# Setup, projection and attention of an adaLN transformer block in one instruction block, with 44 score maxima taken during the projection

## The chip, the core and the metric

The kernel runs on one core of a Trainium2 chip. The metric is the device time of one execution in microseconds (us), median of three runs for the kernel before. The engines are PE (TensorE, matmuls), DVE (VectorE), ACT (ScalarE), POOL (GpSimd) and SP (SyncE, which here only issues DMAs). Each runs its own instruction stream in order, and they meet at semaphores.

## The reference, cut to what matters

One transformer block over 4 batches of 1024 tokens with 256 features: adaptive layer norm, differential attention with 16 heads (32 query and key heads of 8 features), then a mixture of 8 experts. The change touches only the part up to the attention's outputs:

```
mod = (silu(c) @ wmod).reshape(4, 6, 1, 256)      # sa, ca, ga, sb, cb, gb
h = layernorm(x) * (1 + ca) + sa
q, k, v = h @ Wq.T, h @ Wk.T, h @ Wv.T
scores = (q * 8 ** -0.5) @ k.T                      # 32 heads, 1024 x 1024 each
attn_w = softmax(scores)
attn = (attn_w[even heads] - lam * attn_w[odd heads]) @ v
```

## The kernel before

The program is five blocks one after the other: `setup`, `project`, `attend`, `route`, `experts`. Between two blocks every engine waits for the others.

**setup** (L141 to L260) loads the four 256x256 weights and transposes them on PE (L208), computes the six modulation vectors on PE (L214) and DVE (L253 to L260) and writes them to memory (`mod_rows`, L187). POOL fills the key buffers `a_k` with ones (L199).

**project** (L263 to L480) handles the tokens in 8 blocks of 512 (batch `it`, half `r`). For each block DVE takes mean and variance (`norm`, L391 to L397), POOL the reciprocal root (L371), and DVE normalizes (L400) and applies the modulation, which SP has broadcast from `mod_rows` (L402, L405). PE transposes the result (L431), ACT keeps it (L460). PE then makes two query and two key tiles of 128x512 (L440, 8 matmuls of 512 columns for each pair) and the values (L447). Each query or key value is stored as three bf16 parts whose sum is the fp32 value: ACT writes a copy and the first part (L468, L469), DVE the remainder and the second part (L417, L418), POOL the third (L379). SP stores the parts (L342) and the values (L346).

**attend** (L483 to L690) works on 32 quads (4 query-key heads, 2 value heads). A quad has 16 units: a unit is one tile of 128 keys against one half of 512 queries. SP gathers a quad with 37 DMAs (`load_quad`, L129 to L138) into one of 4 buffers. For every unit, PE makes four score tiles (`score`, L603), ACT takes the exponentials (L690), and PE, two units later, multiplies them with the values (`product`, L616). Ahead of that each row of scores needs its maximum: an *item* is 128 queries of one head against all 1024 keys, two matmuls into one of two PSUM tiles `a_mps` (`max_half`, L583) and one DVE reduction (L658). A quad has 32 items, a half has 16. When a half's 16 columns of maxima are there, PE turns them (`turn`, L595), ACT keeps them (L668), POOL splits them in three parts (L563 to L569) and SP writes them as three extra query rows (`place`, six DMAs, L530), so that the score matmul subtracts the maximum itself. The first score of a half waits for its placed rows.

The order is written out by hand. PE's own stream in attention is:

```
for i in range(HALF):                # 16 items, then turn(0)
    ...
for i in range(HALF, HALF + AHEAD):  # 8 more items
    ...
for w in range(UNITS * QUADS):       # 512 units
    i = 2 * w + HALF + AHEAD
    ... score, max_half, score, max_half, product, score, max_half, score, max_half, product
```

SP's stream: quad 0 is loaded inside the projection's last batch, quads 1 to 3 at the start of `attend`, with `place(0)` and `place(1)` between them, then the 4 MB of expert weights `w1s` in eight DMAs (L541), then per quad the output store, the placings and the load of a later quad. `turn(m)` stands at unit 4 of a half (TURN_UNIT), for the half after.

## Time and profile before

| | us |
|---|---|
| median of 3 runs | 2023.96 (2023.92 to 2027.3) |
| the profiled execution | 2023.46 |
| its span | 2021.7 |
| PE busy | 1733.8 (86%) |
| DVE busy | 1638.7 (81%) |
| ACT busy | 1383.8 (68%) |
| POOL busy | 338.7 (17%) |
| mean granted TensorE clock | 0.924 of full speed |

The shares are averages over stages with different limits. Setup, projection and the first maxima fill the first tenth of the span, attention the next six tenths, the routing and the experts the rest. A row of a timeline gives the start, the length, the engine, the line and the tiles of one or several like instructions (x4), and in brackets how long the engine had been idle and what released it. Instructions of one engine overlap by a little, so that twelve in 6.60 us don't take 12 times the length of one.

### The profile page before, as it was taken

The page shows a single profiled execution, that of the slowest core. Times are in us where ns is not written, and L with a number is a line of the kernel's source. Part 1 is how long each engine was busy: PE and PEld are TensorE (multiplying, and loading weights), DVE is VectorE, ACT ScalarE, POOL GpSimd, SP SyncE. Part 2 cuts the span into 40 slices and gives each one's busy share as a digit, 9 for nine tenths or more (in the row PEclk, how much of TensorE's full clock was granted, in tenths as well). Part 3 has the DMA queues.
Part 4 walks back from the last instruction along what each step waited for, and adds up shares of the span by engine and source line. Part 5 has one row for each costly group of instructions (what it writes and reads, how often), then busy time and mean ns, then how long its engine had stood idle before and what let it go on. Part 6 is the DMA issues. An engine that isn't in the chain of part 4 may idle for free. (4 is left out here: it accounts for less than half of the span.)

```text
span 2021.7 us, 42101 instructions
## 1 busy us (share of the span) xinstructions
PE 1733.8 (86%) x15380; PEld 741.3 (37%) x15381; DVE 1638.7 (81%) x2374; ACT 1383.8 (68%) x2645; POOL 338.7 (17%) x559
## 2 busy tenths in 40 slices
PE   3987899999999999999999999999466547999991
PEld 1551122222222222222222222222355536888881
DVE  5887799999999999999999999994588753444446
ACT  1441799999999999999999999999122214444440
POOL 3440011011011011011011011000033331222220
PEclk7995899999999999999999999999766658999996
DMA  3663311111111111111111111100844212222217
GB/s 110 226 208 89 118 38 49 44 38 49 44 39 48 44 39 49 43 41 47 44 40 48 44 40 48 44 12 12 289 152 154 71 66 66 62 63 65 64 55 255
DMA packets 121748, 154.55 MB, mean 76 GB/s; under 512 B 25951, under 2 KB 87524, under 8 KB 121576
## 3 DMA queue, kind: packets, MB, share of 16 engines
q1 hardware_dynamic: 110824, 131.19, 20.4%
q0 software_dynamic: 6528, 16.89, 2.4%
q10 hardware_dynamic: 4224, 4.19, 0.6%
q8 instruction: 106, 1.74, 0.4%
q14 instruction: 66, 0.54, 0.1%
HBM read 91.37 MB, written 61.09 MB: 75 GB/s over the span
## 5 line engine op out<-in xcount | busy, mean ns | idle before, releaser
L658 DVE TENSOR_REDUCE a_negmax<-a_mps 128x1 f32<-128x1024 f32 x1024 | 1175.5, 1217 | 64.4 <-PE a_mps L583 64.4
L690 ACT ACTIVATE a_p<-a_eps 128x512 f32<-128x512 f32 x2048 | 1105.0, 598 | 79.1 <-PE a_eps L603 64.0
L616 PE MATMUL a_ops<-a_p,a_v 128*32 128x256 f32 x8192 | 656.5, 392 | 18.6 <-ACT a_oT L676 18.6
L583 PE MATMUL a_mps<-a_k,a_q 48*128 48x512 bf16 x2048 | 646.9, 390 | 18.0 <-PEq L269 12.9
L603 PE MATMUL a_eps<-a_q,a_k 51*128 51x512 bf16 x2048 | 639.1, 385 | 24.7 <-DMA a_q<-a_mparts 21.1
L616 PEld LDWEIGHTS a_ops<-a_p,a_v 128*32 128x32 f32 x8192 | 163.7, 108 | 427.6 <-issue 246.9
L603 PEld LDWEIGHTS a_eps<-a_q,a_k 51*128 51x128 bf16 x2048 | 127.5, 94 | 480.1 <-ACT a_p L690 398.3
L563 POOL TENSOR_TENSOR a_mparts<-a_mrow,a_unit 16x128 bf16<-16x128 f32 x64 | 28.6, 447 | 1106.0 <-ACT a_mrow L668 1106.0
L1302 DVE TENSOR_SCALAR e_relu<-e_hps 128x512 f32<-128x512 f32 x73 | 50.5, 692 | 143.5 <-PE e_hps L1234 143.5
L1234 PE MATMUL e_hps<-e_xT,e_w 128*128 128x128 f32 x1168 | 148.7, 281 | 14.4 <-issue 13.2
L1234 PEld LDWEIGHTS e_hps<-e_xT,e_w 128*128 128x128 f32 x1168 | 137.6, 194 | 37.1 <-issue 33.0
L583 PEld LDWEIGHTS a_mps<-a_k,a_q 48*128 48x128 bf16 x2048 | 127.3, 94 | 40.0 <-DVE a_negmax L658 26.3
L1243 PE MATMUL e_yps<-w2s,e_hT 128*128 x576 | 136.3, 380 | 0.8 <-ACT e_hT L1287 0.8
L1263 ACT ACTIVATE e_xT<-e_xps 128x256 f32<-128x256 f32 x74 | 28.3, 383 | 124.9 <-PE e_xps L1223 124.9
L1243 PEld LDWEIGHTS e_yps<-w2s,e_hT 128*128 128x128 f32 x576 | 103.9, 190 | 12.1 <-issue 1.0
L1270 ACT ACTIVATE e_w<-w1s 128x1024 f32 x74 | 77.4, 1047 | 38.5 <-POOLq L1178 38.5
L1183 POOL DMA_INDIRECT y_pairs<-e_y,e_dest x72 | 71.5, 994 | 37.1 <-issue 36.6
L1287 ACT ACTIVATE e_hT<-e_relu 128x512 f32<-128x512 f32 x72 | 44.7, 621 | 32.2 <-issue 32.2
L846 POOL DMA_INDIRECT x_rows<-m_h,m_pos x64 | 63.4, 990 | 18.4 <-issue 17.1
L936 ACT ACTIVATE m_tmp<-m_tmp 128x1024 f32<-128x1024 f32 x8 | 8.5, 1057 | 72.3 <-DVE m_tmp L1028 72.3
L869 PE MATMUL m_big<-ident,m_o 128*128 128x128 f32 x256 | 41.5, 327 | 18.2 <-DMA m_o<-o_quads 15.3
L1327 DVE TENSOR_SCALAR e_y<-e_yps,e_wgt 128x256 f32<-128x256 f32 x72 | 34.8, 484 | 26.6 <-PE e_yps L1243 26.6
(188 smaller groups left out, 1215.9 us busy)
## 6 DMA issues: line engine op xcount, KB each, us to landing
o_quads<-a_oT SPq DMA_DIRECT2D x32, 512.0 KB, 2.6
m_o<-o_quads SPq DMA_DIRECT2D x8, 2048.0 KB, 9.9
a_k<-k_parts SPq DMA_DIRECT2D x384, 32.0 KB
a_q<-q_parts SPq DMA_DIRECT2D x768, 16.0 KB
e_x<-x_rows SPq DMA_DIRECT2D x76, 129.5 KB, 2.0
v_quads<-p_vaug SPq DMA_DIRECT2D x8, 1024.0 KB, 5.4
a_v<-v_quads SPq DMA_DIRECT2D x32, 256.0 KB
c_yk<-y_pairs SPq DMA_DIRECT2D x8, 1024.0 KB, 7.9
```

The lines of the kernel that those rows point to most:

```text
L583: last = pe.matmul(mps[i % 2][:, hlf * BLK:(hlf + 1) * BLK], qs[q % NBUF][rows, t // TT, j, t % TT * P:(t % TT + 1) * P], ks[q % NBUF][row ...
L603: pe.matmul(eps[e % 3][:], ks[q % NBUF][rows, f // 2, u % ST * P:(u % ST + 1) * P], qs[q % NBUF][rows, u // ST, f // 2, :], start=True, st ...
L616: last = pe.matmul(ops[32 * f:32 * f + VW, cols], vs[q % NBUF][:, i, (f // 2) * VW:(f // 2 + 1) * VW], probs[u % NPROB][:, f, cols], start ...
L658: dve.tensor_reduce(negmax[m % 2][:, col:col + 1], mps[i % 2][:], AX.X, ALU.max, negate=True).then_inc(mtaken[i % 2], 1)
L690: act.activation(probs[w % NPROB][:, f, :], eps[e % 3][:], ACT.Exp).then_inc(edone, 1)
L846: pool.indirect_dma_start(out=g["xg"], out_offset=bass.IndirectOffsetOnAxis(ap=pos[r][:, k * TT + t:k * TT + t + 1], axis=0), in_=h2[r][:, ...
L1183: pool.indirect_dma_start(out=g["yg"], out_offset=bass.IndirectOffsetOnAxis(ap=dest[s][:, 0:1], axis=0), in_=ys[s][:], in_offset=None, bou ...
L1234: last = pe.matmul(hps[q][:, m * P:(m + 1) * P], w1t[q][:, ce, m * P:(m + 1) * P], xT[q][:, ce, :], start=(ce == 0), stop=(ce == CE - 1))
L1243: last = pe.matmul(yps[q][:, 0:E], hT[q][:, m, :], g["w2s"][:, bass.ds(e, 1), m, :].rearrange("p a e -> p (a e)"), start=(m == 0), stop=(m ...
L1270: act.activation(w1t[q][:].rearrange("p c h -> p (c h)"), g["w1s"][:, bass.ds(e, 1)].rearrange("p a c h -> p (a c h)"), ACT.Copy).then_inc ...
L1287: act.activation(hT[q][:].rearrange("p c t -> p (c t)"), rl[q][:].rearrange("p c t -> p (c t)"), ACT.Square).then_inc(hT_ready[q], 1)
L1302: dve.tensor_scalar(rl[q][:].rearrange("p c t -> p (c t)"), hps[q][:], 0.0, None, ALU.max).then_inc(relu_done[q], 1)
```

## The change

The three blocks `setup`, `project` and `attend` become one, `front`, with no barrier inside. `route` and `experts` stay as they are.

- **Modulation**: the two vectors that the projection needs are computed on PE directly in turned form (`modT`, features on partitions). ACT applies them as scale and bias when it takes the turned rows out of PSUM (`keep_hT`). DVE's three passes over a block (L400, L402, L405) go; ACT normalizes (`normalize`, four instructions of 128x256 with scale and bias from tiles). The full six vectors are computed after block 0.
- **Splitting in three parts**: the remainder moves from DVE to POOL (`residue`), the second part from DVE to ACT (`second_part`), the third stays on POOL (`last_part`).
- **PSUM**: one ring of four banks serves turned rows, queries, keys and values in a fixed sequence of 66 slots; PE may fill a slot when the one four before it has been kept.
- **Maxima**: 44 items are made during blocks 4 to 7, 11 in each, after each ring slot's matmuls on PE, and taken by DVE. In the attention loop a unit has two items, none in 10 evenly spread units, and none from unit 500 on. Six tiles `negmax` instead of two.
- **Loads**: `x` for block n+3 is issued when block n+1 has been normalized, ahead of block n's stores. Quads 0 to 3 are loaded after the stores of blocks 1 to 4. `place(0)` is issued after block 6, `place(1)` and then `w1s` after block 7.
- Some of setup's tiles lie in the buffers of the exponentials.

```diff
-FIRST_TURN = 1
+EARLY = 44
+IDLE_UNITS = 10
+NMAX = 6
...
-            setup(nc, top, sb, pb, sem, locals())
-            project(nc, sb, pb, sem, locals())
-            attend(nc, sb, pb, sem, locals())
+            front(nc, top, sb, pb, sem, locals())
...
+def front(nc, top, sb, pb, sem, g):
...
+        negmax = [sb(c, f"a_negmax{r}", [P, HALF]) for r in range(NMAX)]
+        mps = [pb(c, f"a_mps{r}", [P, T]) for r in range(2)]
+        ring = [pb(c, f"a_ring{r}", [P, BLK]) for r in range(4)]
+        eps, ops = ring[0:3], ring[3]
...
+        def slot_hT(n, ce):
+            return ce if n == 0 else 2 + 8 * (n - 1) + 4 + ce
+        def slot_qk(n, i):
+            return 2 + 8 * n + i + (n == BLOCKS - 1)
+        def slot_v(n, a):
+            return 2 + 8 * n + (6 if n + 1 < BLOCKS else 5) + a
+        FIRST_TURN = slot_v(BLOCKS - 2, 1) + 1
...
+        def early_items(n, k):
+            per, first = EARLY // 4, (n - 4) * (EARLY // 4)
+            return range(first + k * per // 6, first + (k + 1) * per // 6) if n >= 4 else ()
+        def items_by(w):
+            return min(EARLY + 2 * (w - (w * IDLE_UNITS + ALL_UNITS // 2) // ALL_UNITS), QUADS * ITEMS)
...
+            load_x(0)
+            wmv = g["wmod"].rearrange("(c p) n -> p c n", p=P)
+            sp.dma_start(wm[:, :, 0:2 * E], wmv[:, :, 0:2 * E]).then_inc(modT_in, 16)
+            load_w("wq")
+            load_w("wk")
+            load_w("wv")
+            load_x(1)
+            load_w("wo")
+            sp.dma_start(wm[:, :, 2 * E:6 * E], wmv[:, :, 2 * E:6 * E]).then_inc(mod_in, 16)
+            load_small()
+            sp.wait_ge(xn_ready, 1)
+            load_x(2)
+            for n in range(BLOCKS):
+                if n + 3 < BLOCKS:
+                    sp.wait_ge(xn_ready, n + 2)
+                    load_x(n + 3)
+                store_block(n)
+                if n == 2:
+                    sp.wait_ge(mod_ready, 1)
+                    sp.dma_start(g["modd"], mod[:]).then_inc(mod_out, 16)
+                if n == 1:
+                    sp.wait_ge(ks_ones, NBUF)
+                    for r in range(2):
+                        sp.wait_ge(stored[r], STORES)
+                if 1 <= n <= NBUF:
+                    load_quad(sp, g, n - 1, n - 1)
+                if n == BLOCKS - 2:
+                    place(0)
+            place(1)
+            for r in range(2):
+                sp.wait_ge(stored[r], STORES * B)
...
+            def residue(j):
+                pool.wait_ge(kept, slot_qk(j // 4, j % 4) + 1)
+                if j > 1:
+                    pool.wait_ge(part2, j - 1)
+                pool.tensor_tensor(res[j % 2][:], qf[:, j % 4, :], parts[j // 4 % 2][:, j % 4, 0, :], ALU.subtract).then_inc(resid, 1)
+            def last_part(j):
+                pool.wait_ge(part1, j + 1)
+                pool.tensor_tensor(parts[j // 4 % 2][:, j % 4, 2, :], res[j % 2][:], parts[j // 4 % 2][:, j % 4, 1, :], ALU.subtract).then_inc(part2, 1)
...
+            root(0)
+            for r in range(2):
+                pool.memset(vaug[r][:], 0.0).then_inc(g_step, 1)
+            pool.wait_ge(g_step, 2)
+            for r in range(2):
+                pool.memset(vaug[r][:].rearrange("p q t (h c) -> p (q t h) c", h=2)[:, :, 16:17], 1.0).then_inc(v_init, 1)
+            pool.memset(unit[:], 1.0).then_inc(mstep, 1)
+            pool.wait_ge(mstep, 1)
+            root(1)
+            for r in range(NBUF):
+                pool.memset(ks[r][:], 1.0).then_inc(ks_ones, 1)
+            for n in range(BLOCKS):
+                for i in range(4):
+                    j = 4 * n + i
+                    residue(j)
+                    if j:
+                        last_part(j - 1)
+                    if i == 1 and n + 2 < BLOCKS:
+                        root(n + 2)
+                if n == BLOCKS - 1:
+                    last_part(4 * BLOCKS - 1)
+                if n == BLOCKS - 2:
+                    split(0)
...
+            def fill(s):
+                if s < 3:
+                    pe.wait_ge(w_kept, s + 1)
+                elif s > 3:
+                    pe.wait_ge(kept, s - 3)
+                return ring[s % 4]
...
+            def early(n, k):
+                for i in early_items(n, k):
+                    for hlf in range(2):
+                        max_half(i, hlf)
...
+            turn_w(2)
+            turn_w(3)
+            turn_x(0)
+            for n in range(BLOCKS):
+                pe.wait_ge(kept, slot_hT(n, 1) + 1)
+                for i in range(4):
+                    w, to = wT["wq" if i < 2 else "wk"], fill(slot_qk(n, i))
+                    for ce in range(CE):
+                        last = pe.matmul(to[:], w[:, ce, (i % 2) * P:(i % 2 + 1) * P], hT[n % 2][:, ce, :], start=(ce == 0), stop=(ce == CE - 1))
+                    last.then_inc(filled, 1)
+                    early(n, i)
+                if n + 1 < BLOCKS:
+                    turn_x(n + 1)
+                for a in range(2):
+                    to = fill(slot_v(n, a))
+                    for t in range(2 * a, 2 * a + 2):
+                        for ce in range(CE):
+                            last = pe.matmul(to[:, t % 2 * E:(t % 2 + 1) * E], hT[n % 2][:, ce, t * P:(t + 1) * P], wT["wv"][:, ce, :], start=(ce == 0), stop=(ce == CE - 1))
+                    last.then_inc(filled, 1)
+                    early(n, 4 + a)
+                if n == 0:
+                    pe.wait_ge(mod_in, 16)
+                    pe.wait_ge(w_kept, 4)
+                    for k in range(3):
+                        for ce in range(CE):
+                            last = pe.matmul(mps[k // 2][0:B, k % 2 * 512:(k % 2 + 1) * 512], sT[:, ce, :], wm[:, ce, k * 512:(k + 1) * 512], start=(ce == 0), stop=(ce == CE - 1))
+                    last.then_inc(mod_ps, 1)
+                if n == BLOCKS - 2:
+                    turn_max(0, fill(FIRST_TURN)).then_inc(filled, 1)
...
+                items = range(items_by(w), items_by(w + 1))
...
+                for k in range(6):
+                    if k == 1 and n + 2 < BLOCKS:
+                        norm(n + 2)
+                    if k == 4 and n + 2 < BLOCKS:
+                        shifts(n + 2)
+                    for i in early_items(n, k):
+                        take(i)
+            for i in range(EARLY, QUADS * ITEMS):
+                take(i)
...
+            def normalize(n):
+                r = n % 2
+                act.wait_ge(shift_ready, n + 1)
+                for t in range(TT):
+                    last = act.activation(xn[r][:, t, :], xs[r][:, t, :], ACT.Identity, bias=shift[r][:, t:t + 1], scale=rstd[r][:, t:t + 1])
+                last.then_inc(xn_ready, 1)
+            def keep_hT(n):
+                for ce in range(CE):
+                    s = slot_hT(n, ce)
+                    act.wait_ge(filled, s + 1)
+                    act.activation(hT[n % 2][:, ce, :], ring[s % 4][:], ACT.Identity, bias=modT[:, 0, ce, n // 2:n // 2 + 1],
+                                   scale=modT[:, 1, ce, n // 2:n // 2 + 1]).then_inc(kept, 1)
...
+            def second_part(j):
+                act.wait_ge(resid, j + 1)
+                act.activation(parts[j // 4 % 2][:, j % 4, 1, :], res[j % 2][:], ACT.Copy).then_inc(part1, 1)
...
+                if n > 1:
+                    act.wait_ge(stored[n % 2], STORES * (n // 2))
+                for i in range(4):
+                    keep_qk(n, i)
+                    if i:
+                        second_part(4 * n + i - 1)
+                if n + 1 < BLOCKS:
+                    keep_hT(n + 1)
+                second_part(4 * n + 3)
+                keep_v(n)
+                if n + 2 < BLOCKS:
+                    normalize(n + 2)
```

POOL's stream in one projection block. Before (parts are numbered by block parity, res by turn):

```order
L371 TENSOR_TENSOR p_rstd<-p_vare,neg_half 128x4
L378 REGISTER_ALU
L379 TENSOR_TENSOR p_parts1<-p_res0,p_parts1 128x512
L378 REGISTER_ALU
L379 TENSOR_TENSOR p_parts1<-p_res1,p_parts1 128x512
```

Now, for the same block (block 1):

```order
L346 TENSOR_TENSOR p_res0<-p_qf,p_parts1 128x512
L350 TENSOR_TENSOR p_parts0<-p_res1,p_parts0 128x512
L346 TENSOR_TENSOR p_res1<-p_qf,p_parts1 128x512
L350 TENSOR_TENSOR p_parts1<-p_res0,p_parts1 128x512
L340 TENSOR_TENSOR p_rstd1<-p_vare1,neg_half 128x4
L346 TENSOR_TENSOR p_res0<-p_qf,p_parts1 128x512
L350 TENSOR_TENSOR p_parts1<-p_res1,p_parts1 128x512
L346 TENSOR_TENSOR p_res1<-p_qf,p_parts1 128x512
L350 TENSOR_TENSOR p_parts1<-p_res0,p_parts1 128x512
```

POOL had four subtractions and a root in a block, it now has eight and a root, and the root of the block after next stands behind the first two remainders.

SP's stream from the last quad's load to the first quad of attention. Before:

```order
L530 DMA a_q<-a_mparts 1x8x128 x6
...
L135 DMA a_k<-k_parts 8x2x1024
L137 DMA a_q<-q_parts 8x2x512 x2
L138 DMA a_v<-v_quads 128x512
L541 DMA w1s<-in_L_ffn_w 128x2x512 x8
L530 DMA a_q<-a_mparts 1x8x128 x6
L534 DMA o_quads<-a_oT 128x1024
```

Now:

```order
L136 DMA a_v<-v_quads 128x512
L263 DMA q_parts<-p_parts 128x3x512 x2
L263 DMA k_parts<-p_parts 128x3x512 x2
L266 DMA v_quads<-p_vaug 128x8x256
...
L275 DMA a_q<-a_mparts 1x8x128 x6
L315 DMA w1s<-in_L_ffn_w 128x2x512 x8
L275 DMA a_q<-a_mparts 1x8x128 x6
L279 DMA o_quads<-a_oT 128x1024
```

The load of quad 3 (L135 to L138) stood between `place(1)` and `w1s`; now it is behind the stores of block 4, and `w1s` follows `place(1)` at once.

## Rows read from the trace of the kernel before

**Rows 1.** Windows; start:end, length, busy PE PEld DVE ACT POOL, PEclk, DMA share, GB/s

```profile
70.00:85.00 15.00, 12.66 (x44) 7.38 (x43) 12.75 (x25) 7.29 (x16) 7.33 (x6) 1.00 0.69 238
...
180.00:200.00 20.00, 18.01 (x70) 3.15 (x68) 17.02 (x15) 7.71 (x15) 1.72 (x4) 0.50 0.14 37
```

**Rows 2.** Timeline, setup and first block: start, length, engine, line, what [idle before <-releaser]

```profile
3.77 4.75 DVE L229 TENSOR_SCALAR cden<-cexp 128x8 f32<-128x8 f32 x1 [3.77 <-ACT cexp L220]
...
8.15 1.09 PE L208 MATMUL wps<-ident,wq_nat 128*128 128x128 f32 x4 [8.15 <-DMA wo_nat<-in_L_attn_Wo]
...
20.37 2.09 DVE L253 COPY mod<-mps 4x512 f32<-4x512 f32 x3
...
25.00 0.68 DVE L260 TENSOR_TENSOR mod<-gsign,gabs 4x512 f32<-4x512 f32 x1
...
41.28 6.28 PE L440 MATMUL p_fps<-p_hT,wq_T 128*128 128x512 f32 x8 [1.26 <-ACT p_hT L460]
```

**Rows 3.** Timeline, parts of one projection block

```profile
76.66 3.62 PE L447 MATMUL p_vps<-wv_T,p_hT 128*128 128x256 f32 x16
...
80.31 1.21 ACT L474 ACTIVATE p_vaug<-p_vps 128x256 f32<-128x256 f32 x4 [2.35 <-PE p_vps L447]
...
82.35 1.39 DVE L391 BATCH_NORM_STATS2 p_stats<-p_x 128x6 f32<-128x256 f32 x4
...
83.55 3.60 PE L440 MATMUL p_fps<-p_hT,wk_T 128*128 128x512 f32 x8
...
84.44 1.01 POOL L371 TENSOR_TENSOR p_rstd<-p_vare,neg_half 128x4 f32<-128x4 f32 x1 [0.78 <-DVE p_vare L397]
84.67 0.60 ACT L468 ACTIVATE p_qf<-p_fps 128x512 f32<-128x512 f32 x1
```

**Rows 4.** Single lines: count, ns min/median/max, first to last start

```profile
L379 POOL TENSOR_TENSOR p_parts<-p_res,p_parts x32: 1152/1534/1566, 47.5 to 148.3; 128x512 bf16<-128x512 f32 x32
...
L417 DVE TENSOR_TENSOR p_res<-p_qf,p_parts x32: 677/684/1315, 46.3 to 146.2; 128x512 f32<-128x512 f32 x32
...
L946 ACT ACTIVATE m_tmp<-x1s,m_shift,m_rstd x32: 583/585/600, 1475.3 to 1630.3; 128x256 f32<-128x256 f32 x32
```

**Rows 5.** DMA issues of 28 to 160 us: count, KB each, median us to landing

```profile
v_quads<-p_vaug SPq DMA_DIRECT2D x8, 1024.0 KB, 5.4
...
p_x<-in_L_attn_query SPq DMA_DIRECT2D x6, 512.0 KB, 3.9
```

**Rows 6.** Timeline, first maxima and first score

```profile
160.97 18.81 DVE L658 TENSOR_REDUCE a_negmax<-a_mps 128x1 f32<-128x1024 f32 x16 [12.79 <-PE a_mps L583]
...
189.39 0.63 PE L603 MATMUL a_eps<-a_q,a_k 51*128 51x512 bf16 x1
```

**Rows 7.** Timeline, SP around w1's load, and the score behind it

```profile
205.74 4.06 SPq L530 DMA_DIRECT2D a_q<-a_mparts  x6
...
223.54 4.89 SPq L541 DMA_DIRECT2D w1s<-in_L_ffn_w  x8
228.47 4.18 SPq L530 DMA_DIRECT2D a_q<-a_mparts  x6
...
239.14 0.60 PE L603 MATMUL a_eps<-a_q,a_k 51*128 51x512 bf16 x1 [9.58 <-DMA a_q<-a_mparts]
```

**Rows 8.** ACT's timeline at both ends of the attention

```profile
247.20 0.60 ACT L676 ACTIVATE a_oT<-a_ops 128x512 f32<-128x512 f32 x1 [0.88 <-PE a_ops L616]
...
1382.55 0.60 ACT L676 ACTIVATE a_oT<-a_ops 128x512 f32<-128x512 f32 x1 [0.22 <-PE a_ops L616]
...
1390.34 6.60 ACT L690 ACTIVATE a_p<-a_eps 128x512 f32<-128x512 f32 x12 [0.29 <-PE a_eps L603]
...
1401.38 0.60 ACT L676 ACTIVATE a_oT<-a_ops 128x512 f32<-128x512 f32 x1 [0.28 <-PE a_ops L616]
```

**Rows 9.** Waits of 250 to 1380 us (total, times, longest), and the page's maxima group

```profile
PE a_eps L603 <- DMA a_q<-a_mparts: 11.2, 35, 1.1
...
L658 DVE TENSOR_REDUCE a_negmax<-a_mps 128x1 f32<-128x1024 f32 x1024 | 1175.5, 1217 | 64.4 <-PE a_mps L583 64.4
```

More of the change, by code:

```diff
@@ L483, in attend @@
[L483 to L490 removed]
+        names = ("wq", "wk", "wv", "wo")
+        pbuf = sb(c, "a_p", [P, NPROB, 4, BLK])
+        probs = [pbuf[:, r] for r in range(NPROB)]
@@ L543, in _ @@
                 if q:
-                    store(q - 1)
+                    store_o(q - 1)
                     place(2 * q + 1)
@@ new lines, in _ @@
+            pe.wait_ge(s_id, 1)
+            turn_w(0)
+            turn_w(1)
+            pe.wait_ge(s_ready, 1)
+            pe.wait_ge(modT_in, 16)
+            for a in range(2):
+                for cf in range(CE):
+                    col = 512 + (a * CE + cf) * B
+                    for ce in range(CE):
+                        last = pe.matmul(mps[1][:, col:col + B], wm[:, ce, a * E + cf * P:a * E + (cf + 1) * P], sT[:, ce, :], start=(ce == 0), stop=(ce == CE - 1))
+            last.then_inc(modT_ps, 1)
@@ L648, in _ @@
+            for w in range(ALL_UNITS - LAG, ALL_UNITS):
                 for side in range(2):
@@ L652, in _, with norm @@
         def _(dve):
-            for i in range(QUADS * ITEMS):
+            st = Steps(dve, v_step)
+            def norm(n):
+                r = n % 2
+                dve.wait_ge(x_in[r], 16 * (n // 2 + 1))
+                for t in range(TT):
+                    ins = dve.bn_stats(stats[:, t, :], xs[r][:, t, :])
+                st.done(ins)
+                dve.memset(carry[:], 0.0)
+                for t in range(TT):
+                    ins = dve.bn_aggr(mv[r][:, t, :], stats[:, t, :])
+                st.done(ins)
+                dve.tensor_scalar(vare[r][:], mv[r][:, :, 1], EPS, None, ALU.add).then_inc(var_ready, 1)
@@ new lines, in keep_w @@
+            def keep_w(i):
+                n = names[i]
+                dve.wait_ge(w_turned, i + 1)
+                nat = w_bank(i)[:, 0:CE * E].rearrange("p (c e) -> p c e", c=CE)
+                if n == "wo":
+                    dve.tensor_scalar(wT[n][:], nat, subw[:, 0:1], None, ALU.mult).then_inc(w_kept, 1)
+                else:
+                    dve.tensor_copy(wT[n][:], nat).then_inc(w_kept, 1)
+            dve.wait_ge(e_ready, 1)
+            st.done(dve.tensor_scalar(cexp[:], cexp[:], 1.0, None, ALU.add))
@@ new lines, in _ @@
+            st.done(dve.reciprocal(crec[:], cexp[:]))
+            dve.wait_ge(c_in, 16 * CE)
+            dve.tensor_tensor(sT[:], cT[:], crec[:], ALU.mult).then_inc(s_ready, 1)
+            norm(0)
+            keep_w(0)
+            keep_w(1)
+            shifts(0)
+            dve.wait_ge(modT_ps, 1)
+            mt = mps[1][:, 512:512 + 2 * CE * B].rearrange("p (a c b) -> p a c b", a=2, c=CE)
+            dve.tensor_copy(modT[:, 0], mt[:, 0])
+            dve.tensor_scalar(modT[:, 1], mt[:, 1], 1.0, None, ALU.add).then_inc(modT_ready, 1)
@@ new lines, in _ @@
+            keep_w(2)
+            norm(1)
+            shifts(1)
+            dve.wait_ge(lam_in, 16 * (4 + P // 16))
+            st.done(dve.tensor_scalar(subw[:], subn[:], 1.0 - LAMBDA_INIT, ROOT_SCALE, ALU.mult, ALU.mult))
+            keep_w(3)
+            for i in range(2):
+                st.done(dve.tensor_tensor(lp[:, i, :], lv[:, 2 * i, :], lv[:, 2 * i + 1, :], ALU.mult))
+            dve.reduce_sum(ls[:], lp[:], axis=AX.X).then_inc(l_sum, 1)
+            dve.memset(g["lam_sign"][:, 0:1], 1.0)
```

523 lines of the change are left out of this document (166 added, 357 removed).

## The prediction

> **What bounds the kernel now.** I read the windows first, then the timeline where a stage begins, then single lines, and last the waits of the attention. In a projection window [rows 1] no engine is full: PE 12.7 of 15 us, DVE 12.8, ACT and POOL about half, DMA 0.69. The reader should see a chain there, not a full engine. It runs over DVE, which normalizes, modulates and splits. Before the first score come three more stretches: setup, with the first query matmul at 41.3 [rows 2]; the projection; and the first maxima, DVE alone for 18.8 us, until the first score at 189.4 [rows 6], with PE at half clock to 200 [rows 1]. In the attention the copies of a half's output lie (1382.55 - 247.20) / 60 = 18.92 us apart, and 18.83 in the last half, which has no maxima at all [rows 8]. So ACT's chain bounds the attention: its exponentials follow each other at (6.60 - 0.60) / 11 = 0.545 us, 17.5 us for 32, and the rest is the output copy, the turned maxima and short waits. PE's waits there [rows 9] are for placed rows, none for DVE. One place stands out: a score waits 9.6 us for its placed rows at 239.1, and the clock is half after it (0.60 us for a score) [rows 7]. Those rows were issued behind the 4 MB of w1.
>
> **Setup.** The barrier, the write of the modulation to memory and its broadcast go, and x(0) is third in SP's stream. Four weights of 1 MB in total had landed at 8.15 [rows 2]. With x(0) in front of them I take x(0) at 5.8 and the key weight at 8.5. DVE's statistics take 84.44 - 82.35 = 2.1 us, POOL's root 1.0 [rows 3], so the root is there at 9. PE turns two weights (1.1 us each [rows 2]), DVE copies them, and the shift is ready at 12. Normalizing on ACT is L946's form: 0.585 us for one, some 2.1 us for four [rows 4]. Turned rows at half clock 2 us, two copies on ACT at 0.8 (0.6 for 512 elements [rows 3], 0.2 for scale and bias from tiles, my estimate from L946). First query matmul: **17** instead of 41.3.
>
> **Blocks 0 to 3.** The chain of a block is now ACT's first copy pair (1.1 us), on POOL four remainders, three last parts and one root, then on ACT the last second part (0.6), the values (1.2) and the next normalization (2.1). The remainder on POOL is not in the trace. From below it costs 1.15, L379's shortest, the same size with the output in bf16; from above 1.53, L379's median, when DVE held it up [rows 4]. I take 1.15, because L379 alone beside DVE's statistics takes 1.15 [rows 4] and DVE's cast is gone. 7 x 1.15 + 1.0 + 0.4 for gaps = 9.4, and the block takes 1.1 + 9.4 + 0.6 + 1.2 + 2.1 = **14.4**. PE has 7.2 + 3.6 + 1.1 = 11.9 (16 matmuls at 0.45, the values 3.62 [rows 3], transposes). Before, blocks took (189.4 - 41.3 - 28.4 - 12.8) / 8 = 13.4, with 28.4 from the first maximum to the first score and 12.8 that DVE stood idle ahead of it [rows 6]: the projection itself does not get faster. The Trainium skill (SBUF — State Buffer, the rule on the shared port) has a copy, cast or tensor_scalar of DVE lock POOL out and a tensor_reduce never. By it the remainders stay at 1.15 beside the maxima; L379's two durations agree so far.
>
> Block 0 is longer. POOL fills the four key buffers (7 us, as before) after root(1), from 16.5 to 23.5, and the first remainder stands behind that. Its chain ends at 36, and PE makes the full modulation (12 matmuls, 5.2) after the values, to 37.2. Block 1 starts on ACT at **38**. There DVE first finishes the modulation, 25.68 - 20.37 = 5.3 us [rows 2], ahead of norm(3), and POOL's root(3) waits for it 1.4 us. Block 2 starts at 53.8, block 3 at 68.2. A DVE scale of the subln weights next to POOL's memsets can be held as `cden` was (4.75 us [rows 2]); I have it waiting until 23.5 and hidden, since its parameters land at about 18 and wo's transpose is used much later.
>
> **SP in blocks 2 to 5.** A quad's 37 DMAs take SP 223.54 - 209.80 = 13.7 us [rows 7]; five stores and a load of x add 2.9 at 0.5 each. That is 16.6 us per block, more than the block's 14.4. Quad 0 is loaded only when block 1's stores have landed: value store at 52, 5.4 to landing [rows 5]. So SP is at x(5) at 71, which lands at 74.7 (3.9 [rows 5]); norm and root end at 77.8, and POOL would have been done with that root at 75. Behind POOL's root wait two remainders, ACT's second parts and the stores. Block 4 starts at 68.2 + 14.4 + 2.8 = 85.4. x(6) lands at 91.3, x(7) at 107.9.
>
> **Blocks 4 to 7** carry 11 maxima each. DVE needs 11 x 1.15 (1175.5 / 1024 [rows 9]) = 12.6, plus 2.1 for norm; PE 11.9 plus 22 bf16 matmuls of 512 columns. For those I take 0.2, half of L440's fp32 ones: a unit of 2.35 us in the attention holds eight of them and eight products; with 0.45 as the upper end they cost 10. 11.9 + 4.1 = 16. In block 4 the items stand on DVE behind norm(6), which waits for x(6) until 91.3: 93.4 + 10 x 1.15 = 105. In block 5 norm(7) ends at 110, items at 121.7. Blocks 6 and 7 run at PE's 16 and 15.5. All is kept at **153**, where the first score can start, with row maxima placed already. Before: 189.4. Gain **36.4**.
>
> **Start of the attention.** From first score to the second output copy it took 247.20 - 189.39 = 57.8 us [rows 6, 8]. That holds half clock until 200, the 9.6 us wait and half clock after it. Warm, the first copy follows after 39 exponentials: 18.83 + 7 x 0.55 + 0.2 = 22.9, the second 18.83 later, 41.7. `place(1)` ended 16.8 us after the first score and keeps its place or comes earlier. w1 now follows at once: its issue at 223.54 let the rows behind it go at 239.1, 15.6 later [rows 7], so it is through by about +32. `place(2)` is ready at about +31.5, its rows needed at +37.7 and landed at about +37. The stall goes. Gain **16.1**. What is late next is `place` itself, the 0.3 us at half of the halves as before [rows 9].
>
> **The rest of the attention.** Ten units without items and the lead of 44: nothing, since a half without maxima takes 18.83 against 18.92. Upper bound 60 x 0.09 = 5.4 us. Twelve such units at the end stay. ACT's work is the same. Route and experts are the same code: 0.
>
> **Sum.** 36.4 + 16.1 = 52.5. The profiled execution took 2023.5, 0.5 below the median. 2023.5 - 52.5 = **1971**.
>
> **Rivals.**
> 1. w1 still delays a placing (`place(2)` queued behind it, or a later start of w1): 9.6 plus 3 at half clock come back, 1984. For it: the two times differ by little. Chance 0.10.
> 2. POOL's remainders at 1.34 to 1.53: 7 x 0.19 to 0.38 in each of four blocks, 1976 to 1982. Chance 0.12. The Trainium skill (GPSIMD Engine Reference, Performance versus the Vector engine) puts two-input subtraction at 1.96 times DVE's time, that is 0.684 x 1.96 = 1.34 here; L379 against L417 is 1.15 to 0.684, 1.69 times [rows 4].
> 3. x lands sooner than SP's count says and DVE and PE overlap fully: blocks 3 to 7 lose 10 us, and the idle units give a little, 1960. Chance 0.12.
> 4. Maxima and projection take turns: each block from 4 on costs 11.9 + 12.6 = 24.5 instead of 16, first score 34 later, 2005. The two mps tiles allow only one item of lead. Against it: between two items PE has a slot's own 0.9 us to do. Chance 0.05.
> 5. **Slower.** POOL is the one engine that gets more work in the chain, eight subtractions for four. With p us each the first score comes at about 69 + 55 p + 20 (p above 1.6): 7 p in each of 8 blocks, and at most 20 for the wait on x and the maxima that don't hide under it. It decides from p = 2.1: first score at 205, and both gains together gone. At 2.3 the time is 2023.5 + 26 - 16 = 2034. For it: the output is fp32, and DVE's tensor instructions can hold POOL. Against: L379 never took over 1.57. Chance 0.06, of which 0.01 within 0.2%.
>
> **Numbers.** My forecast has 0.55. Low 1956 takes in rival 3 and its unit bound. High 1990 takes in 1 and 2 together; it leaves out 4 and 5, 0.11. Faster by over 0.2% (4 us, about what a measurement can tell here) in all but 5: 0.94, same 0.01, slower 0.05.
>
> **What would show it.** First query matmul near 17; first score near 153; block starts 14 to 17 us apart; remainders at 1.15; SP issuing without a break from 57 to 125; output copies 18.8 to 18.9 apart from the first pair on, with no wait of 9 us at a score. It is wrong if POOL's mean is above 1.3, if DVE's maxima leave PE idle for more than 3 us in blocks 5 to 7, or if the halves change.

## The result, and the profile after

The changed kernel takes 2001.3 us (median of 4 runs, 1997.3 to 2004.3), the kernel before 2023.95: a ratio of 0.9883, 95% interval 0.9863 to 0.9903. It is faster by 22.7 us, and I had forecast 52.5 us and the range 1956 to 1990. Sign right, size wrong, outside the range. The profiled execution took 2001.64, its span is 1999.2.

The windows of the changed kernel, in stretches set by its own events (columns as in [rows 1]):

```profile
52.00:66.00 14.00, 13.95 (x40) 7.78 (x40) 2.58 (x8) 10.84 (x22) 9.83 (x10) 0.81 0.48 160
66.00:81.00 15.00, 12.05 (x41) 6.78 (x40) 0.00 (x0) 8.99 (x20) 6.24 (x6) 1.00 0.28 74
81.00:96.00 15.00, 6.15 (x8) 2.13 (x9) 4.28 (x12) 6.61 (x14) 6.54 (x6) 0.51 0.70 236
96.00:110.00 14.00, 4.76 (x11) 1.13 (x9) 2.76 (x11) 3.20 (x6) 4.22 (x5) 0.74 0.65 203
...
162.00:178.00 16.00, 16.00 (x57) 6.61 (x56) 12.47 (x11) 7.50 (x16) 11.90 (x13) 1.00 0.44 146
178.00:184.00 6.00, 4.13 (x21) 0.91 (x17) 5.64 (x5) 4.87 (x10) 0.00 (x0) 0.97 0.89 294
184.00:191.00 7.00, 6.83 (x43) 1.29 (x47) 5.00 (x6) 3.73 (x8) 0.00 (x0) 0.54 0.00 0
```

From 66 to 81 VectorE does nothing at all; from 81 to 110 no engine is half busy, and TensorE's granted clock is 0.51 to 96 and 0.74 from there to 110. At 162 to 178 the kernel runs as it should: TensorE 16.0 of 16.

Setup is as forecast. Its timeline:

```profile
5.95 1.41 DVE L539 BATCH_NORM_STATS2 p_stats<-p_x 128x6 f32<-128x256 f32 x4 [1.44 <-DMA p_x<-in_L_attn_query]
...
17.61 3.70 PE L488 MATMUL a_ring<-p_hT,wq_T 128*128 128x512 f32 x8 [0.94 <-ACT p_hT L629]
```

GpSimd's groups over the whole projection answer to [rows 4]: the remainder (L346), whose price had to be bounded, and the third part (L350).

```profile
L350 POOL TENSOR_TENSOR p_parts<-p_res,p_parts 128x512 bf16<-128x512 f32 x32 | 37.5, 1174 | 0.0
L346 POOL TENSOR_TENSOR p_res<-p_qf,p_parts 128x512 f32<-128x512 f32 x32 | 36.9, 1153 | 46.9 <-ACT p_parts L637 45.5
```

Its first matmuls of a block start at 17.6, 36.8, 52.1, 66.2, 89.9, 122.7, 145.2 and 162.3, the first score at 178.5 (forecast 153, before 189.4 [rows 6]). The blocks that start at 66 to 145 take 23.6, 32.8, 22.5 and 17.1 us. SP's timeline shows why (a quad's 36 loads of `a_k` and `a_q` are left out ahead of each `a_v`):

```profile
53.55 6.51 SPq L263 DMA_DIRECT2D k_parts<-p_parts  x2
60.10 0.49 SPq L266 DMA_DIRECT2D v_quads<-p_vaug  x1
...
78.36 0.68 SPq L136 DMA_DIRECT2D a_v<-v_quads  x1
79.08 0.43 SPq L245 DMA_DIRECT2D p_x<-in_L_attn_query  x1
79.56 1.03 SPq L263 DMA_DIRECT2D q_parts<-p_parts  x2
80.64 2.52 SPq L263 DMA_DIRECT2D k_parts<-p_parts  x2
83.20 1.24 SPq L266 DMA_DIRECT2D v_quads<-p_vaug  x1
84.48 1.09 SPq L302 DMA_DIRECT2D mod_rows<-a_p  x1
...
101.44 0.35 SPq L136 DMA_DIRECT2D a_v<-v_quads  x1
101.84 0.43 SPq L245 DMA_DIRECT2D p_x<-in_L_attn_query  x1
...
122.96 0.35 SPq L136 DMA_DIRECT2D a_v<-v_quads  x1
123.35 0.43 SPq L245 DMA_DIRECT2D p_x<-in_L_attn_query  x1
```

The loads of x(5), x(6) and x(7) are asked for at 79.1, 101.8 and 123.4, 21.5 to 22.8 us apart, though the buffer of x(5) was free at 56.1, when ScalarE had normalized x(3). VectorE's timeline shows who pays:

```profile
83.57 1.40 DVE L539 BATCH_NORM_STATS2 p_stats<-p_x 128x6 f32<-128x256 f32 x4 [19.37 <-DMA p_x<-in_L_attn_query]
...
107.16 1.41 DVE L539 BATCH_NORM_STATS2 p_stats<-p_x 128x6 f32<-128x256 f32 x4 [11.31 <-DMA p_x<-in_L_attn_query]
```

In the attention the output copies answer to [rows 8]:

```profile
205.41 0.60 ACT L664 ACTIVATE a_oT<-a_ring 128x512 f32<-128x512 f32 x1 [0.22 <-PE a_ring L457]
224.20 0.60 ACT L664 ACTIVATE a_oT<-a_ring 128x512 f32<-128x512 f32 x1 [0.22 <-PE a_ring L457]
...
1377.48 0.60 ACT L664 ACTIVATE a_oT<-a_ring 128x512 f32<-128x512 f32 x1 [0.28 <-PE a_ring L457]
1393.32 0.60 ACT L664 ACTIVATE a_oT<-a_ring 128x512 f32<-128x512 f32 x1 [1.46 <-PE a_ring L457]
```

From the second copy to the 63rd it takes (1377.48 - 224.20) / 61 = 18.91 us per half, before (1401.38 - 247.20) / 61 = 18.92: no difference. The 9.6 us wait for placed rows is gone: between the first score and the second copy TensorE waits 0.2 us for them. From the first score to the second copy it takes 45.7 us, 57.8 before, 41.7 forecast. What is missing from the forecast is thus 25.5 us ahead of the first score, 4.0 in the first two halves, and 1.4 behind the start of the last copy (605.9 from 1393.3, against 604.5 from 1417.2 in the trace of before): 30.9, where 2001.6 - 1971 is 30.6.

### The profile page after: what moved, and what is told of

Its sections match the earlier page's. It is cut to its first block and busy times, and to the rows that moved or that the text cites. A ratio compares the mean times of both kernels' runs of the same rounds, so it can differ in the third digit from the quotient of the medians.

```text
span 1999.2 us, 41802 instructions
## 1 busy us (share of the span) xinstructions
PE 1737.1 (87%) x15396; PEld 742.2 (37%) x15397; DVE 1563.0 (78%) x2272; ACT 1419.9 (71%) x2717; POOL 366.1 (18%) x591
## 5 line engine op out<-in xcount | busy, mean ns | idle before, releaser
L706 ACT ACTIVATE a_p<-a_ring 128x512 f32<-128x512 f32 x2048 | 1105.2, 598 | 57.9 <-PE a_ring L444 42.8
L457 PE MATMUL a_ring<-a_p,a_v 128*32 128x256 f32 x8192 | 654.9, 392 | 18.8 <-ACT a_oT L664 18.8
L444 PE MATMUL a_ring<-a_q,a_k 51*128 51x512 bf16 x2048 | 636.2, 383 | 14.3 <-DMA a_q<-a_mparts 8.8
L422 PE MATMUL a_mps<-a_k,a_q 48*128 48x512 bf16 x2048 | 629.9, 384 | 14.4 <-DVE a_negmax L557 14.2
L457 PEld LDWEIGHTS a_ring<-a_p,a_v 128*32 128x32 f32 x8192 | 163.9, 108 | 426.2 <-issue 244.4
L444 PEld LDWEIGHTS a_ring<-a_q,a_k 51*128 51x128 bf16 x2048 | 127.8, 94 | 467.5 <-ACT a_p L706 395.7
L862 POOL DMA_INDIRECT x_rows<-m_h,m_pos x64 | 63.4, 990 | 18.4 <-issue 17.4
```

The lines of the kernel that those rows point to most:

```text
L422: last = pe.matmul(mps[i % 2][:, hlf * BLK:(hlf + 1) * BLK], qs[q % NBUF][rows, t // TT, j, t % TT * P:(t % TT + 1) * P], ks[q % NBUF][row ...
L444: pe.matmul(eps[e % 3][:], ks[q % NBUF][rows, f // 2, u % ST * P:(u % ST + 1) * P], qs[q % NBUF][rows, u // ST, f // 2, :], start=True, st ...
L457: last = pe.matmul(ops[32 * f:32 * f + VW, cols], vs[q % NBUF][:, i, (f // 2) * VW:(f // 2 + 1) * VW], probs[u % NPROB][:, f, cols], start ...
L706: act.activation(probs[w % NPROB][:, f, :], eps[e % 3][:], ACT.Exp).then_inc(edone, 1)
L862: pool.indirect_dma_start(out=g["xg"], out_offset=bass.IndirectOffsetOnAxis(ap=pos[r][:, k * TT + t:k * TT + t + 1], axis=0), in_=h2[r][:, ...
```

## The experiments

Three theories stood after that. **A**: SP is late with x, because x stands behind a quad's 37 loads and five stores. **B**: the maxima and the projection take turns on TensorE and VectorE. **C**: GpSimd, with its second subtraction, is the bound. The table has medians, ratios to the kernel before on the same chip, and from the traces the first score, the second output copy and the us between them. A ratio's interval tells more than the difference of two medians, which are often of different chips. All edits are to the changed kernel, but for e7's.

| run | edit | us | ratio, 95% interval | first score | 2nd copy | between |
|---|---|---|---|---|---|---|
| changed | | 2001.3 | 0.9883 (0.9863 to 0.9903) | 178.5 | 224.2 | 45.7 |
| e1 | x ahead of the quad | 1990.6 | 0.9829 (0.9804 to 0.9854) | 162.9 | 209.6 | 46.7 |
| e2 | quads in blocks 1, 3, 5, 6 | 1995.1 | 0.9848 (0.9830 to 0.9867) | 167.2 | 215.8 | 48.6 |
| e3 | e1 and e2 | 1986.8 | 0.9821 (0.9791 to 0.9851) | 159.2 | 207.7 | 48.5 |
| e4 | 24 early maxima | 1992.8 | 0.9839 (0.9823 to 0.9856) | 169.8 | 214.1 | 44.4 |
| e5 | x asked for by ScalarE | 1984.4 | 0.9794 (0.9759 to 0.9829) | 161.8 | 206.7 | 44.9 |
| e6 | third part in its own block | 1996.3 | 0.9847 (0.9813 to 0.9880) | 171.9 | 217.6 | 45.7 |
| e7 | before, w1 later | 2014.0 | 0.9939 (0.9916 to 0.9961) | 190.5 | 235.4 | 44.9 |
| e8 | no idle units | 2000.2 | 0.9860 (0.9828 to 0.9893) | 177.9 | 223.7 | 45.8 |
| e9 | e2, e5, e6 | 1970.9 | 0.9743 (0.9727 to 0.9760) | 146.2 | 192.6 | 46.4 |
| e10 | e5, e6, 24 maxima, later quads and w1 | 1965.0 | 0.9712 (0.9696 to 0.9728) | 140.8 | 184.8 | 44.0 |
| e11 | e10 and fillers | 1962.6 | 0.9682 (0.9658 to 0.9706) | 140.5 | 182.4 | 42.0 |
| e12 | e9, 24 maxima | 1972.2 | 0.9736 (0.9711 to 0.9760) | 142.7 | 192.3 | 49.6 |

### SP's order: e1, e2, e3

e1 asks for x(n+4) behind block n's stores, ahead of the quad, and for x(3) ahead of the loop:

```diff
+            sp.wait_ge(xn_ready, 2)
+            load_x(3)
             for n in range(BLOCKS):
-                if n + 3 < BLOCKS:
-                    sp.wait_ge(xn_ready, n + 2)
-                    load_x(n + 3)
                 store_block(n)
+                if n + 4 < BLOCKS:
+                    sp.wait_ge(xn_ready, n + 3)
+                    load_x(n + 4)
```

> The load of x for block n+4 is issued after block n's stores and ahead of the quad's 37 DMAs; all else as in the change. Theory A (x queued behind the quad loads on SP is what stretches blocks 3 to 5): DVE's waits for x (19.4, 11.3 and 1.3 us in the changed kernel) go, the first score moves from 178.5 to about 168 (then the stores behind the quads, which ACT waits for, are next), time about 1991. Theory B (PE and DVE take turns on the maxima): blocks 4 to 7 keep their 33, 22, 17 and 16 us, less only block 3's wait, first score at about 172 or later. Theory C (POOL's doubled work is the limit): no change, first score at 178.

e2 spreads the quads:

```diff
-                if 1 <= n <= NBUF:
-                    load_quad(sp, g, n - 1, n - 1)
+                if n in (1, 3, 5):
+                    load_quad(sp, g, n // 2, n // 2)
                 if n == BLOCKS - 2:
                     place(0)
+                    load_quad(sp, g, 3, 3)
```

> Quads 0 to 3 are loaded after the stores of blocks 1, 3, 5 and 6 in place of 1 to 4. Theory A: x(5) is as late as before (behind quad 0), but x(6) is not behind a quad, and stores come sooner; first score at about 165 to 168, time about 1990. Theories B and C: first score not before 175.

e3 has both edits.

> Both edits, x ahead of the quads and quads spread over blocks 1, 3, 5, 6. Theory A: no wait for x and few for stores, blocks at 14.4 and 16, first score at 150 to 156, time 1973 to 1979, faster than the change by more than 1%. Theory B: first score at 165 or later, since blocks 4 to 7 stay above 20 us. Theory C: no gain over the changed kernel.

x(5) asked for at 60.7 instead of 79.1 brings the first score 15.6 us forward; spreading alone 11.3; both 19.3. No computation was changed, so A carries most of the loss. The sizes expected came out in part: e1's first score is 5 us earlier than A's 168 and its time of 1990.6 is A's 1991, e2's time is 5 us above A's 1990, and e3 misses both of A's ranges (150 to 156, 1973 to 1979) by 3 and 8 us, though it stays well clear of B's 165 or later. So A was not all of it: in e1 VectorE still waits 13.7 us for x, and ScalarE 11.1 for the stores that free its tiles, which now stand behind a quad. In e2 and e3 quad 3 has pushed the second placing back, and a score at 190.9 and 182.9 waits 1.8 us for its rows, so less of the gain arrives in the time.

### Fewer early maxima: e4 and e8

```diff
-EARLY = 44
-IDLE_UNITS = 10
+EARLY = 24
+IDLE_UNITS = 0
```

> 24 items during the projection in place of 44, and no idle units in the attention (24 ahead and two in each unit, as in the kernel before). Theory A: blocks 4 and 5 are held by x, so they shorten only by the reductions that stand behind the norm (5 x 1.15 in each), first score at about 168, time 1990 if the attention's halves stay at 18.8. Theory B: each of four blocks loses 5 x 2.2 = 11 us or so of turn-taking in the limit, first score below 160.

e8 has only `IDLE_UNITS = 0`.

> The changed kernel without the ten units in which no item is taken: items run two to a unit from the 44 on and end earlier. The prediction gave the idle units nothing (0 to 5.4 us in all). If that holds, 1999 to 2003, the halves 18.7 to 18.9 as before; and then the 8.5 us that 24 early maxima without idle units gave are all of the count of maxima in the projection. Rival: idle units cost or give something of their own, more than 3 us off 2001 either way.

Twenty maxima fewer bring the first score 8.7 us forward, and the idle units by themselves are worth nothing (2000.2). The 169.8 is near A's 168 and far from B's below 160. So B has a small share at most, 0.44 us for each early maximum while SP is late as well, of which A's own forecast had counted the reductions that stand behind the late norm.

### x on a queue of its own: e5

```diff
+                if n + 4 < BLOCKS:
+                    act.wait_ge(xn_ready, n + 3)
+                    act.dma_start(xs[n % 2][:], xv[(n + 4) // 2, n % 2]).then_inc(x_in[n % 2], 16)
```

behind `normalize(n + 2)` on ScalarE; SP loads x up to x(3) only.

> Only who issues x(4) to x(7) changes: ScalarE issues x(n+4) itself, right after it has normalized n+2, so x stands behind no quad and no store on SP. Theory A (x queued behind quads and stores on SP is what made blocks 3 to 5 long): x(6) is issued near 71 and x(7) near 86 instead of 102 and 123, VectorE's waits for p_x fall from 33.5 us to under 8, first score 153 to 160, time 1981 to 1989. Rival R1 (the DMA engines are full between 60 and 100, and x lands late whoever asks for it): x(6) lands after 84 all the same, first score 163 to 170 as with the loads moved on SP, time 1989 to 1995. Rival R2 (the block is bound by VectorE's maxima or GpSimd): first score over 170.

The time lies in A's range, the first score 1.8 us above it. The waits of 20 to 160 us by a DMA show what took the place of x (total, times, longest):

```profile
ACT p_qf L636 <- DMA v_quads<-p_vaug: 25.0, 4, 8.1
DVE p_stats L539 <- DMA p_x<-in_L_attn_query: 0.9, 1, 0.9
```

The wait for x is gone (33.5 us in the changed kernel) and 25.0 us of waits for stores are in its place: with a quad in every block SP comes round only every 20 us, whatever it carries. A holds as "SP's round", not as "x is late". R1 (x lands late whoever asks for it) and R2 (maxima or GpSimd, first score over 170) fall.

### GpSimd's order: e6

```diff
                     residue(j)
-                    if j:
+                    if i:
                         last_part(j - 1)
...
-                if n == BLOCKS - 1:
-                    last_part(4 * BLOCKS - 1)
+                last_part(4 * n + 3)
```

> Only GpSimd's order changes: the third part of a block's last group of keys comes at the end of its own block instead of behind the next block's first remainder. The store of that group was issued at 60.1 where I had predicted 52. If that order is why (theory), block 1's last key store goes out near 54 to 55, quad 0 and x(5) 4 to 5 us earlier (x(5) near 74), first score 170 to 175, time 1993 to 1998. Rival: GpSimd now waits for ScalarE's second part in each block (about 0.8 us x 8), SP's own 22 us per block stays, and what is won is lost: first score 176 to 185, time 2000 to 2008.

The value store of block 1 goes out at 54.2 instead of 60.1 and the load of x(5) at 73.5 instead of 79.1, and all three numbers expected came out (171.9, 73.5, 1996.3). SP's timeline of e6:

```profile
54.22 0.53 SPq L266 DMA_DIRECT2D v_quads<-p_vaug  x1
...
72.75 0.68 SPq L136 DMA_DIRECT2D a_v<-v_quads  x1
73.47 0.43 SPq L245 DMA_DIRECT2D p_x<-in_L_attn_query  x1
```

### The stall of w1 by itself: e7

```diff
-            for n in range(NEXP):
-                sp.dma_start(g["w1s"][:, n], g["w1"][n].rearrange("(c p) h -> p c h", p=P)).then_inc(g["w_loaded"], 16)
...
                 if q + 1 < QUADS:
                     place(2 * q + 2)
+                if q == 0:
+                    for n in range(NEXP):
+                        sp.dma_start(g["w1s"][:, n], g["w1"][n].rearrange("(c p) h -> p c h", p=P)).then_inc(g["w_loaded"], 16)
```

in the kernel before.

> The kernel before with one edit: the 4 MB of w1 are issued behind the placing of the third half instead of ahead of it. It measures by itself the term of 16.1 us that I gave to the start of the attention. Theory: the wait of 9.6 us at 239 and the half clock behind it go, first score stays at 189, the second output copy comes at 234 to 237 instead of 247.2, time 2011 to 2014. Rival: another transfer or the clock is late there in its place, second output copy at 240 or later, time 2017 or more.

```profile
216.56 0.60 ACT L677 ACTIVATE a_oT<-a_ops 128x512 f32<-128x512 f32 x1 [0.22 <-PE a_ops L617]
235.37 0.60 ACT L677 ACTIVATE a_oT<-a_ops 128x512 f32<-128x512 f32 x1 [0.22 <-PE a_ops L617]
```

2014.0 as expected, against 2026.5 on the same chip: the stall with the half clock behind it was worth 12 us. This is how much of the 22.7 us of the change comes from there; the rest, 11, is the earlier first score. From first score to second copy it takes 44.9 us without the stall, near the changed kernel's 45.7, where TensorE waits 0.2 us for placed rows. So the 4 us missing there are no new wait for rows.

### All of it: e9, e10, e12

e9 has the edits of e2, e5 and e6.

> Three edits on SP's and GpSimd's order together: x(4) to x(7) issued by ScalarE, quads loaded in blocks 1, 3, 5 and 6 only, the third part in its own block. Theory A (SP's 20 to 22 us per block with a quad, 13.7 to 16 for the quad and 4.4 to 6 for the stores behind it, is the bound, and what was left in the run with x on its own queue are waits for stores): ScalarE's 25 us of waits for stores fall under 10, first score 150 to 155, second output copy 45 to 46 us later as in every run so far, time 1973 to 1980. Rival (maxima and projection share PE and VectorE, so blocks 4 to 7 take 17 or more anyway): first score 156 to 161, time 1980 to 1987.

SP's timeline of e9, with blocks without a quad between those with one, and the only waits for a DMA from 20 to 155 us:

```profile
73.58 0.35 SPq L136 DMA_DIRECT2D a_v<-v_quads  x1
...
86.11 1.50 SPq L266 DMA_DIRECT2D v_quads<-p_vaug  x1
...
103.32 0.35 SPq L136 DMA_DIRECT2D a_v<-v_quads  x1
```

```profile
ACT p_qf L636 <- DMA v_quads<-p_vaug: 2.9, 1, 2.9
DVE p_stats L539 <- DMA p_x<-in_L_attn_query: 0.7, 1, 0.7
```

The first score comes at 146.2, 32.3 us before the changed kernel's, and the time is 1970.9; both are 2 to 4 us better than the ranges of theory A (150 to 155, 1973 to 1980). The traced execution is not the median: it took 1976.9 and loses some 5 us between the second and the 63rd copy, of which I know no cause, so its rows are read only up to the second copy. Block 3 takes 13.3 us, blocks 4 to 7 17.4, 17.4, 17.1 and 16.2, with the same computation on every engine. So GpSimd, with both its subtractions of every group, fits a block of 13.3 us, and C falls. The rival had three of its four blocks right (17 or more), not its first score (156 to 161), since the blocks ahead of them are shorter. Maxima and projection together make a block of 17, not 24.5, and in blocks 4 and 5, which 84 to 112 lies in, TensorE is busy 96% of the time:

```profile
84.00:98.00 14.00, 13.46 (x53) 6.04 (x51) 11.65 (x11) 10.87 (x23) 9.98 (x9) 1.00 0.73 239
98.00:112.00 14.00, 13.46 (x54) 6.42 (x54) 12.55 (x20) 8.20 (x17) 10.04 (x9) 1.00 0.67 218
```

e12 is e9 with 24 early maxima and no idle units.

> As e9 with 24 early maxima instead of 44 and no idle units, and nothing else: what in e10's 6 us are the maxima, and what is the loading of quads. If the maxima cost in the projection what TensorE and VectorE take for them (theory B): first score 140 to 143 as in e10, time 1964 to 1968. If most of e10's gain was SP's queue without quad 2: first score 144 to 146, time 1968 to 1972.

The first score, 142.7, is in the first case's range (140 to 143), the time is in neither's: the first score is 3.5 us earlier, but the start of the attention is 3.2 us longer. SP's timeline and TensorE's of e12 tell why:

```profile
135.53 5.99 SPq L275 DMA_DIRECT2D a_q<-a_mparts  x6
...
154.67 0.35 SPq L136 DMA_DIRECT2D a_v<-v_quads  x1
...
159.30 5.97 SPq L275 DMA_DIRECT2D a_q<-a_mparts  x6
165.38 4.20 SPq L316 DMA_DIRECT2D w1s<-in_L_ffn_w  x8
```

```profile
142.72 0.37 PE L444 MATMUL a_ring<-a_q,a_k 51*128 51x512 bf16 x1 [2.54 <-DMA a_q<-a_mparts]
...
166.37 0.61 PE L444 MATMUL a_ring<-a_q,a_k 51*128 51x512 bf16 x1 [3.53 <-DMA a_q<-a_mparts]
```

The first score itself waits 2.5 us for the rows of the first placing, which went out at 135.5. Without that wait it would come at 140.2, 6.0 us before e9's. The blocks agree: one takes 13.3 us without maxima (block 3), 15.6 with six (block 4 of e12) and 17.4 with eleven (block 4 of e9), so an early maximum costs some 0.37 us there. The placing of the second half stands behind quad 3 and block 7's stores and goes out at 159.3, 16.6 us after the first score, and takes 6.0 instead of 4.1 us; the scores wait for it for 3.5 us and run on at half clock. The sooner the first score, the tighter this is.

e10 takes the quads out of its way: `load_quad` in blocks 1 and 4 for quads 0 and 1, quad 2 behind the first placing, quad 3 behind the second, and w1 behind the third, with e5, e6 and e4's constants:

```diff
-                if 1 <= n <= NBUF:
-                    load_quad(sp, g, n - 1, n - 1)
+                if n in (1, 4):
+                    load_quad(sp, g, n // 4, n // 4)
                 if n == BLOCKS - 2:
                     place(0)
+                    load_quad(sp, g, 2, 2)
             place(1)
...
+            load_quad(sp, g, 3, 3)
...
```

> As the run before with 24 early maxima instead of 44, no idle units, only quads 0 and 1 loaded in blocks 1 and 4, quad 2 in block 6, quad 3 after the second placing, and w1 behind the third placing. The 20 maxima cost 8.8 us in the projection when SP was the bound too. If each still costs some 0.4 us there: first score 6 to 9 us earlier than in the run before, 143 to 149, the halves stay at 18.7 to 18.9, time 1966 to 1974. Rival: the maxima hid under GpSimd's chain of 14.4 us all along once SP lets go: first score within 3 us of the run before, same time within 3 us.

The first score comes at 140.8, 5.4 us before e9's, a little less than the 6 to 9 expected, though below the range of 143 to 149, which went by e9's forecast and not by its result; the time is 1965.0, 1 us under its range. Since e12's would be at 140.2 without its wait, the 5.4 us are the maxima, and what moving the quads gave is the start of the attention, 44.0 us against e12's 49.6.

### The clock at the start of the attention: e11

```diff
                     if n % 2 == 1 and w >= LAG:
                         product(w - LAG, n // 2)
+                    if n % 2 == 1 and w < LAG:
+                        for hlf in range(2):
+                            pe.matmul(ops[:], qs[0][0:TERMS, 0, 0, 0:P], ks[0][0:TERMS, 0, hlf * BLK:(hlf + 1) * BLK], start=True, stop=True)
```

> As e10 with eight matmuls added that compute nothing that is used: four in each of the first two attention units, into the bank of the outputs before its first use, where TensorE stands idle 0.3 us at a time for VectorE's maxima. The question is the start of the attention, 44 to 46 us from the first score to the second output copy in every run against the 41.7 I had predicted. Theory C (the clock falls to half for 6 to 8 us because TensorE idles between the first scores, and half clock costs the 3 to 4 us): clock stays 1.0 or falls later and shorter, first score to second copy 41 to 43, time 2 to 3 us under e10. Rival C1 (the clock falls anyway, from the load of the units before or from the lost product slots): half clock as long as before, 44 or more, same time or up to 2 us longer from the added work.

("Theory C" is that text's own; it is not GpSimd's.) The windows of e10, and below them of e11:

```profile
142.00:146.00 4.00, 3.78 (x15) 0.75 (x15) 4.00 (x4) 3.75 (x8) 0.00 (x0) 0.67 0.23 62
146.00:150.00 4.00, 4.00 (x26) 0.67 (x24) 2.83 (x3) 1.95 (x5) 0.00 (x0) 0.50 1.04 331
150.00:154.00 4.00, 4.00 (x44) 1.03 (x42) 3.49 (x3) 3.73 (x8) 0.00 (x0) 0.98 1.06 363
```

```profile
142.00:146.00 4.00, 3.69 (x27) 1.15 (x25) 4.00 (x5) 3.85 (x9) 0.00 (x0) 1.00 0.29 68
146.00:150.00 4.00, 4.00 (x44) 1.10 (x40) 4.00 (x5) 3.58 (x8) 0.00 (x0) 1.00 1.05 357
150.00:154.00 4.00, 4.00 (x44) 1.16 (x46) 3.92 (x4) 3.56 (x8) 1.73 (x4) 1.00 1.02 345
```

TensorE's granted clock stays at 2.4 GHz where it had been 1.2 for some 6 us, and 44 matmuls run from 146 to 150 instead of 26. First score to second copy: 42.0, near the 41.7 that I had forecast for a warm start. The medians, 1962.6 and 1965.0, are of different chips, and their intervals overlap (0.9658 to 0.9706, 0.9696 to 0.9728): that e11 is faster than e10 is shown for the stretch, not for the whole.

## Why the prediction was wrong

**Setup (17): right.** 17.6.

**Blocks 0 to 3 (GpSimd's remainder at 1.15): right within 2.5 us up to block 3's start.** ScalarE started blocks 1 to 3 at 38.8, 56.2 and 70.2 (38, 53.8, 68.2), and the remainder takes 1.153. Rivals 2 and 5 fall. By the Trainium skill (GPSIMD Engine Reference, Performance versus the Vector engine), which has 1.96 times VectorE's time for an add of 2048 elements, the estimate was 1.34; the measured ratio to VectorE's 0.684 is 1.69 here, and the measurement decides. The remainder took 1142 to 1157 ns in all blocks, those with maxima on VectorE too. The Trainium skill (SBUF — State Buffer, Who interferes with whom) has a tensor_reduce never contend with GpSimd, and the trace agrees. What block 1 took more is VectorE's modulation: from 37.0 to 45.8, 8.8 us where I had read 5.3 from a stretch without GpSimd's subtractions beside it, so that the norm behind it, and GpSimd's root, came late.

**SP in blocks 2 to 5: the step that failed.** It said "That is 16.6 us per block". Measured: 21.5 to 22.8. Between the loads of x(5) and x(6) lie 0.5 for x, 4.9 for five stores (I took 0.5 each; the two query stores took that, the key and value stores behind them 1.25 each), 1.1 for the modulation's store, which I had left out, and 16.2 for the quad (I took 13.7 from the attention, where the DMA share is 0.21). Of that quad four loads are slow: the first three take 3.4 us, where the next three take 1.0, and a fourth takes 1.4 instead of 0.3. The DMA share is 0.96 from 79.5 to 85.6, where the stores' issues lengthen. That the full engines hold the queue up is my reading of the two together; no run took the traffic away and left the issues. Such issues stood already in the trace of the kernel before, whose query stores have 0.39 us as the median and 1.35 as the longest (count, ns min/median/max, first to last start):

```profile
L342 SPq DMA_DIRECT2D q_parts<-p_parts x16: 372/392/1352, 48.8 to 147.8; - x16
```

The first of these rounds also began late: "value store at 52" was 60.1. I had looked at ScalarE and the stores' landing, and not at GpSimd's order, in which the third part of a block's last keys stands behind the next block's first remainder; e6 gives back 6 us with that alone (6.6 at the first score). x(6) thus landed at 107.2 instead of 91.3, x(7) at 127.7 instead of 107.9.

**Why 5 us per round cost 25.** As I read the trace, the chain has no slack once VectorE waits: root, remainders, second parts and stores stand behind x, the maxima behind the norm, and TensorE, idle for up to 11 us at a time, comes back at half clock (0.51 from 81 to 96, four query matmuls of 3.8 instead of 2.0 us). With the waits removed (e9) the first score is at 146.2: the forecast of 153 was even 7 too high for the work itself, since blocks 2 and 3 take 13.3 and x is there in time. That e9 then takes 1970.9, the 1971 of the forecast, is luck: its first score is 7 us earlier and its start of the attention 5 us longer than forecast. I had the right mechanism (SP's queue named, its count made) and a duration read in a place where nothing competed.

**Blocks 4 to 7 (16): nearly right** where SP doesn't interfere: 17.1 and 16.2 in the last two, 17.4 for blocks 4 and 5 in e9. The price of a maximum was right, 4.1 us for eleven; it comes on top of the block's 13.3, not of the 11.9 that I had counted for TensorE alone. Rival 4 (24.5) falls, though its time of 2005 is near the measured one.

**Start of the attention (gain 16.1): mis-sized.** The stall went, as forecast, for 12 (e7); the warm start that the 41.7 assumed did not come. In the two units before the first products TensorE waits 0.3 us for VectorE at each maximum, and the clock is then half for 6 to 7 us. e11's fillers give back 2.0 us of e10's 44.0. The other 1.7 between the changed kernel's 45.7 and e10's 44.0 was not tested; with 24 early maxima alone (e4) it is 44.4, and TensorE's waits for VectorE there are 1.8 us in the changed kernel and 0.5 in e10. The timeline of the changed kernel:

```profile
180.78 0.39 PE L422 MATMUL a_mps<-a_k,a_q 48*128 48x512 bf16 x1 [0.31 <-DVE a_negmax L557]
...
181.91 0.39 PE L422 MATMUL a_mps<-a_k,a_q 48*128 48x512 bf16 x1 [0.31 <-DVE a_negmax L557]
```

**The rest of the attention (0), idle units (0), route and experts (0): right.** The rivals 1 and 3 did not come; rival 1's mechanism, placed rows behind a long transfer, came back in e2, e3 and e12.

## What to carry to other kernels

Read how long a DMA queue takes for its instructions in the very stretch where the new order puts them: here a quad's issues took 18% and a key or value store's 150% longer than I had counted, where the DMA engines were nearly full, and a round counted at 16.6 us, already more than a block's 14.4, became one of 22. For a store or load count every instruction ahead of it on every engine that releases it, and move the loads that a chain waits for off the queue that carries bulk loads (ScalarE issuing x gave 17 us at the first score). Then look for what stands behind the same backlog: here it was the stores, and after them the placed rows. A wait on the chain can cost more than its length: here TensorE came back at half clock.
